# An integer matmul stage spread over its two neighbours, and another split of the convolution's taps

### What does this kernel compute?

```python
x = x + L0_attn(layernorm(x))
x = x + L0_xattn(layernorm(x), ctx)     # 16 heads, 154 keys
x = x + L0_ffn(layernorm(x), rhs)       # the integer stage
x = x + L1_attn(layernorm(x))           # gated linear attention
x = x + L1_xattn(layernorm(x), ctx, mask)
x = x + L1_ffn(layernorm(x))            # ternary weights, convolution of 3 taps

def L0_ffn(lhs, rhs):
    lhs_scale = max(amax(abs(lhs), axis=2), 1e-12) / 127
    rhs_scale = max(amax(abs(rhs), axis=0), 1e-12) / 127
    q_lhs, q_rhs = round(lhs / lhs_scale), round(rhs / rhs_scale)
    return (q_lhs @ q_rhs) * lhs_scale * rhs_scale

def L1_ffn(x):
    h = bit_linear(x, w1)                # activations on 255 levels, weights on 3
    h = silu(depthwise_conv1d(h, conv_w) + conv_b)
    return bit_linear(h, w2)             # scale of a weight: mean(abs(w))
```

### What was edited?

`int8_stage` is gone. Its blocks 0 to 2 become steps Iq (turn), Jq (multiply; scale and add), sq (moments), Rq (reciprocal root) in the first cross-attention, each behind a named step of the list; aq sums the weights' absolute values there. Block 3 is quantised (yq, zq), turned, multiplied and added in the gated stage's head, where Mq and mq make the ternary weights' scales. The head's lists get another order. Several buffers of the gated stage and of the mask are lent from others that are free, and the integer buffers are allocated once for the whole kernel. In the last stage `BN_TAPS` goes from 4 to 2 and the lists get another order.

```diff
+XA_ADDED = {
+    "PE": {("T", 1, 7): "I0", ("T", 2, 7): "J0 I1", ("W", 2, 7): "J1 I2", ("O", 3, 6): "J2"},
+    "ACT": {("r", 0, 0): "a0", ("r", 1, 2): "a1", ("T", 1, 7): "I0", ("T", 2, 7): "I1", ("N", 0, 7): "I2 R0 R1 R2"},
+    "DVE": {("N", 0, 6): "J0 s0", ("N", 0, 7): "J1 s1", ("O", 3, 6): "J2 s2"},
+}
...
+def integer_product(nc, R, dve, n, ps, at, sc, own, count, signal):
+
+    for s in range(SUB):
+        ins = nc.vector.scalar_tensor_tensor(sc[:, s * D:(s + 1) * D], ps[:, at + s // 2, s % 2 * D:(s % 2 + 1) * D],
+                                             R.sc[:, n * SUB + s:n * SUB + s + 1], R.wrow[:, :], ALU.mult, ALU.mult)
+    ins.then_inc(own, 1)
+    dve.wait_ge(own, count)
+    nc.vector.tensor_tensor(R.x[:, tokens(n, 0, SUB)], sc[:, 0:SUB * D], R.x[:, tokens(n, 0, SUB)], ALU.add).then_inc(signal, 1)
...
+                elif st == "Jq":
+                    dve.wait_ge(i_out, n + 1)
+                    dve.wait_ge(i_done, n)
+                    integer_product(nc, R, dve, n, ps, bank(st, n, u), i_sc, i_own, n + 1, i_done)
+                elif st == "sq":
+                    dve.wait_ge(i_done, n + 1)
+                    dve.wait_ge(moments_ready, NB - 1)
+                    added.begin(n, 1)
+                    block_stats(nc, R, added, carrier, i_moments, n)
...
-def int8_stage(nc, R):
...
 GLA_HEAD = {
-    "PE": "Xb0 Xa0 Xa1 Xb1 F0 Xa2 Xb2 H0 L0 F1 H1 L1 H2 H3 F2 H4 Xb3 H5 Xa3 H6 H7 H8 L2 H9 F3 H10 L3 H11 H12 H13 H14 H15",
-    "DVE": "N0 p0 N1 N2 z0 y0 N3 z1 y1 g0 g1 z2 y2 z3 y3 g2 g3",
-    "ACT": "xb0 xa0 p0 xa1 xa2 xb1 f0 h0 f1 xb2 h1 h2 n0 n1 l0 l1 h3 h4 f2 xb3 xa3 h5 h6 h7 h8 f3 h9 h10 n2 l2 n3 h11 h12 h13 h14 h15 l3",
+    "PE": "Xb0 Xa0 Xa1 Xb1 F0 Xa2 Xb2 H0 L0 F1 Iq3 H1 L1 H2 H3 Jq3 H4 F2 H5 Mq0 H6 H7 H8 L2 H9 H10 Xb3 Xa3 H11 F3 L3 H12 H13 H14 H15",
+    "DVE": "N0 p0 N1 yq3 N2 zq3 z0 y0 jq3 sq3 z1 y1 N3 g0 g1 mq0 z2 y2 z3 y3 g2 g3",
+    "ACT": "xb0 xa0 p0 xa1 xa2 xb1 f0 f1 xb2 iq3 h0 h1 h2 n0 n1 l0 l1 rq3 h3 h4 f2 h5 h6 h7 h8 h9 h10 xb3 xa3 h11 f3 n2 l2 n3 l3 h12 h13 h14 h15",
 }
...
+            elif st == "Jq":
+                heads = -(-heads // 2) * 2
+                bank[st, n], heads = heads % 8, heads + 2
+                uses = (bank[st, n], bank[st, n] + 1)
...
 BN_BODY = {
-    "PE": "K@3+1 B@2+2 V-10 h1-0 C1-1 A@0+2 Q-8 C0-1 h0-0 R-5",
-    "ACT": "s0-4 n-8 b@3+2 t-10 s1-3 a@1+2 r-8",
-    "DVE": "l@0+0 e1-1 y@1+3 d1-2 d0-2 e0-1 z@1+3 m-6 v-10",
+    "PE": "V-10 B@3+2 C1-2 K@1+0 h0-0 C0-2 R-6 Q-8 h1-0 A@1+2",
+    "ACT": "b@3+2 r-8 n-7 a@1+2 s1-2 t-8 s0-2",
+    "DVE": "l@2+0 d1-3 e0-1 y@1+3 z@3+3 d0-3 m-7 e1-1 v-10",
 }
 BN_TURNS = NB * SUB
-BN_TAPS = 4
+BN_TAPS = 2
```

More of the change, by code:

```diff
@@ L385, in front_stage @@
         vp, vd = [sb(f"v{n}", 2 * VP) for n in range(2)], [sb(f"vd{n}", D) for n in range(2)]
-        a = [sb("a0", 4 * 512), R.t["bw1"]]
+        a = [R.xq[:, :].bitcast(F32), R.t["bw1"]]
         ot, ynew, state, upd = sb("ot", D), [sb(f"ynew{n}", D) for n in range(2)], sb("state", KD * 2 * DH), sb("upd", KD * 2 * DH)
@@ L818, in _, with integer_turn, integer_matmul @@
             block_rstd(nc, R, act, logs_ready, 0, NB - 1)
+def integer_turn(nc, R, n, ps, at, signal):
+    for k in range(KD):
+        for s in range(SUB):
+            ins = nc.tensor.transpose(ps[:, at, :].bitcast(BF16)[:, (k * SUB + s) * P:(k * SUB + s + 1) * P], R.xq[:, (n * SUB + s) * D + k * P:(n * SUB + s) * D + (k + 1) * P],
+                                      R.ident_b[:, :])
+    ins.then_inc(signal, 1)
+def integer_matmul(nc, R, xt, ps, at, signal):
+    for s in range(SUB):
+        for k in range(KD):
+            ins = nc.tensor.matmul(ps[:, at + s // 2, s % 2 * D:(s % 2 + 1) * D], xt[:, k * BLK + s * P:k * BLK + (s + 1) * P],
+                                   R.wq[:, k * D:(k + 1) * D], start=(k == 0), stop=(k == KD - 1))
+    ins.then_inc(signal, 1)
+def integer_product(nc, R, dve, n, ps, at, sc, own, count, signal):
+    for s in range(SUB):
+        ins = nc.vector.scalar_tensor_tensor(sc[:, s * D:(s + 1) * D], ps[:, at + s // 2, s % 2 * D:(s % 2 + 1) * D],
[3 more added lines that the diff above has]
+    nc.vector.tensor_tensor(R.x[:, tokens(n, 0, SUB)], sc[:, 0:SUB * D], R.x[:, tokens(n, 0, SUB)], ALU.add).then_inc(signal, 1)
 ROW0 = (0, MT[0], MT[0] + MT[1])
@@ L858, in xattn_order @@
             order.append((st, i if st in "XQOxSr" else n, 2 * i + half))
+            if layer == 0:
+                order += [(add[0] + "q", int(add[1]), int(add[1])) for add in XA_ADDED[engine].get(order[-1], "").split()]
             if (engine, st, i) == ("DVE", "x", 0):
@@ L884, in xattn_stage @@
          e_ready, w_done, rd_own, rd_ready, o_saved, out_ready, x_done, mask_ready, mask_own, cut_ready, parts_own, tail_own,
-         cleared, carrier, moments_ready, logs_ready, rstd_ready, quant_own, quantised, late_own, late_made, late_logs, late_rstd) = (
+         cleared, carrier, moments_ready, logs_ready, rstd_ready, quant_own, quantised, late_own, late_made, late_logs, late_rstd,
+         i_turned, i_saved, i_out, i_own, i_done, i_tail, i_moments, i_logs, sums_own) = (
             sem(n) for n in "xn_ready turned xt_saved q_ready q_saved k_ready k_saved v_ready v_saved "
@@ L888, in xattn_stage @@
             "e_ready w_done rd_own rd_ready o_saved out_ready x_done mask_ready mask_own cut_ready parts_own tail_own "
-            "cleared carrier moments_ready logs_ready rstd_ready quant_own quantised late_own late_made late_logs late_rstd".split())
+            "cleared carrier moments_ready logs_ready rstd_ready quant_own quantised late_own late_made late_logs late_rstd "
+            "i_turned i_saved i_out i_own i_done i_tail i_moments i_logs sums_own".split())
         xn, xt = sb("xn", SUB * D), sb("xt", KD * BLK)
@@ L901, in xattn_stage @@
             pen = [sb(f"pen{n}", 8 * 2 * PAIR, BF16) for n in range(3)]
+            i_xt, i_sc, sizes = [xt[:, :].bitcast(BF16)[:, n * KD * BLK:(n + 1) * KD * BLK] for n in range(2)], xn, R.xq[:, 2 * SUB * D:]
         else:
             mb, mf, far = sb("mb", NT // B * PAIR, BF16), sb("mf", NT // B * CTX), sb("far", NT // B * CTX)
-            cap, cap_u = sb("cap", 2 * T, BF16), sb("cap_u", 2 * T, BF16)
+            cap, cap_u = [R.t[n][:, :].bitcast(BF16) for n in ("gWv", "gWg")]
         ps = ctx.enter_context(nc.psum_tensor(L + "ps", [P, 8, 512], F32))
@@ L931, in xattn_stage @@
             else:
-                uses = [((st, n, u, 0), {"X": (xt_saved, n + 1), "Q": (q_saved, n + 1), "O": (x_done, n + 1), "P": (mt_saved, u + 1), "K": (k_saved, 1),
+                uses = [((st, n, u, 0), {"Iq": (i_saved, n + 1), "Jq": (i_own, n + 1), "X": (xt_saved, n + 1), "Q": (q_saved, n + 1), "O": (x_done, n + 1), "P": (mt_saved, u + 1), "K": (k_saved, 1),
                                          "V": (v_saved, n + 1), "M": (max_made, u * 8 + n + 1), "W": (o_saved, u + 1)}[st])]
@@ L948, in _ @@
         def _(dve):
-            shifts, tail, quant = Chain(dve, parts_own), Chain(dve, tail_own), Chain(dve, quant_own)
+            shifts, tail, quant, added = Chain(dve, parts_own), Chain(dve, tail_own), Chain(dve, quant_own), Chain(dve, i_tail)
             def zeros(u, m):
@@ L1043, in _ @@
                     dve.wait_ge(rstd_ready, n + 1)
+                    if layer == 0 and n == 2:
+                        dve.wait_ge(sums_own, 2)
                     quantise(nc, R, dve, quant, n, "yz".index(st), 1e-12 if layer == 0 else 1e-5, n, quantised)
+                elif st == "Jq":
[7 more added lines that the diff above has]
+                    block_stats(nc, R, added, carrier, i_moments, n)
         @block.gpsimd
@@ L1156, in _ @@
                     ins.then_inc(out_ready, 1)
+                elif st == "Iq":
+                    pe.wait_ge(quantised, n + 1)
+                    wait_free(pe, st, n, u)
+                    integer_turn(nc, R, n, ps, bank(st, n, u), i_turned)
+                elif st == "Jq":
+                    pe.wait_ge(i_saved, n + 1)
+                    wait_free(pe, st, n, u)
+                    integer_matmul(nc, R, i_xt[n % 2], ps, bank(st, n, u), i_out)
         @block.scalar
@@ L1197, in _ @@
                     block_rstd(nc, R, act, logs_ready, n).then_inc(rstd_ready, 1)
-def int8_stage(nc, R):
[L1202 to L1300, removed]
-                    act.wait_ge(R.s_b, 16 * len(LENT))
[L1302 to L1308, removed]
-                act.wait_ge(moments_ready, i + 1)
-                block_rstd(nc, R, act, logs_ready, i)
@@ new lines, in _ @@
+                elif st == "aq":
+                    act.wait_ge(R.s_b, 16 * len(LENT))
+                    act.wait_ge(sums_own, n)
+                    nc.scalar.activation(sizes, W[f"bw{n + 1}"][:, :], ACT.Abs, accum_out=R.wsum[:, n:n + 1]).then_inc(sums_own, 1)
+                elif st == "Iq":
+                    act.wait_ge(i_turned, n + 1)
+                    act.wait_ge(i_out, max(n - 1, 0))
```

(75 more changed lines are left out.)

### What did one profiled run look like?

The page is one execution under the profiler, slowest core; times in us unless marked ns, Lnnn a source line. Parts: engine busy times, 40 slices in busy tenths (PEclk is TensorE's granted clock), DMA queues, the critical chain, the costliest instruction groups (busy, mean ns, idle before and its releaser), DMA issues. The chain is left out here.

```text
span 937.0 us, 18866 instructions
## 1 busy us (share of the span) xinstructions
PE 842.5 (90%) x6849; PEld 527.8 (56%) x6858; DVE 655.6 (70%) x2295; ACT 396.8 (42%) x780; POOL 51.3 (5%) x56
## 2 busy tenths in 40 slices
PE   3999997997799999972999999997999998899996
PEld 2666776884355444541547778785435344355665
DVE  6776775347886888839535546567887797878885
ACT  1444353222143434523674343442154443446777
POOL 2231221000000000000000000004000000000000
PEclk8899999999899999986899999999899998999999
DMA  9600002000000000000000000000000000000002
GB/s 334 214 2 2 2 3 91 1 0 1 1 2 1 2 1 2 1 1 0 1 1 2 1 2 1 1 2 1 1 2 1 1 2 1 1 1 1 1 24 68
DMA packets 11947, 18.21 MB, mean 19 GB/s; under 512 B 2640, under 2 KB 8400, under 8 KB 11472
## 3 DMA queue, kind: packets, MB, share of 16 engines
q1 hardware_dynamic: 11856, 17.00, 5.1%
HBM read 14.90 MB, written 2.10 MB: 18 GB/s over the span
## 5 line engine op out<-in xcount | busy, mean ns | idle before, releaser
L1186 ACT ACTIVATE xa_w<-xa_ps 103x1024 f32<-103x1024 f32 (+1 forms) x96 | 92.5, 1021 | 84.8 <-PE xa_ps L1132 65.1
L1101 PE MATMUL xa_ps<-xa_kb,xa_qt 32*128 32x308 f32 x512 | 78.6, 481 | 10.0 <-DVE xa_mx L968 5.2
L968 DVE CUSTOM_DVE_ANT_0 xa_junk<-xa_ps,xa_far 128x154 bf16<-128x154 f32 x256 | 63.5, 312 | 17.2 <-PE xa_ps L1101 17.1
L955 DVE TENSOR_SCALAR xa_pen<-xa_ps 128x616 bf16<-128x616 f32 x64 | 50.8, 794 | 25.5 <-PE xa_ps L1101 25.4
L968 DVE CUSTOM_DVE_ANT_0 xa_junk<-xa_ps,xa_pen 128x154 bf16<-128x154 f32 x256 | 66.0, 313 | 2.2
L1116 PE MATMUL xa_ps<-xa_qt,xa_kb 32*103 32x512 f32 (+1 forms) x384 | 57.7, 630 | 4.3 <-ACT xa_w L1186 2.7
L1101 PEld LDWEIGHTS xa_ps<-xa_kb,xa_qt 32*128 32x128 f32 x512 | 33.6, 188 | 46.6 <-issue 39.8
L1911 PE MATMUL bn_ps<-bn_hs,diag 128*128 128x512 f32 x112 | 53.2, 598 | 1.7 <-issue 1.7
L1146 PE MATMUL xa_ps<-xa_w,xa_vb 103*32 103x512 f32 (+1 forms) x384 | 50.6, 596 | 0.4
L1146 PE MATMUL xa_ps<-xa_w,w_den_rows 103*32 103x512 f32 (+1 forms) x384 | 50.2, 592 | 0.0
L968 DVE DVE_READ_ACCUMULATOR2_ANT xa_mx<- 128x1 f32 x512 | 42.0, 82 | 0.0
(11 more groups left out here) (285 smaller groups left out, 1741.7 us busy)
## 6 DMA issues: line engine op xcount, KB each, us to landing
x_res<-in_x SPq DMA_DIRECT2D x4, 512.0 KB, 5.4
w_bw<-in_bw SPq DMA_DIRECT2D x2, 1024.0 KB, 5.9
out_x<-x_res SPq DMA_DIRECT2D x4, 512.0 KB, 2.9
w_w<-in_w SPq DMA_DIRECT2D x2, 512.0 KB, 6.2
w_decay<-in_decay SPq DMA_DIRECT2D x1, 1024.0 KB, 8.0
w_ctx<-in_ctx SPq DMA_DIRECT2D x1, 616.0 KB, 9.2
w_x_wq<-in_x_wq SPq DMA_DIRECT2D x2, 256.0 KB, 7.7
w_x_wk<-in_x_wk SPq DMA_DIRECT2D x2, 256.0 KB, 7.7
```

Source lines behind the costliest of these rows:

```text
L955: nc.vector.tensor_scalar(pen[u % 3][:, m * 2 * PAIR:(m + 1) * 2 * PAIR].rearrange("p (g k) -> p g k", g=2), ps[:, at:at + 2, 0:PAIR], 0.0 ...
L968: ins = nc.vector.tensor_tensor_reduce(junk[:, at * CTX:(at + 1) * CTX], ps[:, bank("M", m, u) + h // 2, off:off + CTX], mask, 1.0, -3e38, ...
L1101: ins = nc.tensor.matmul(ps[:, bank(st, n, u) + g, 0:PAIR], qt[i % 2][r, kk * BLK + s * P:kk * BLK + (s + 1) * P], kb[b][kk][r, :], start= ...
L1186: nc.scalar.activation(w[(u * 3 + n) % 5][0:MT[n], h * 2 * BLK:(h + 1) * 2 * BLK].rearrange("p (g n) -> p g n", g=2), ps[0:MT[n], at:at + ...
```

### How long did it take before?

| what | value |
|---|---|
| time, median of 3 runs | 936.38 us (936.02 to 936.77) |
| profiled execution: its own time, its span | 938.9 us, 937.0 us |
| mean granted TensorE clock | 0.960 |
| busy share PE, DVE, ACT | 90%, 70%, 42% |
| the integer stage, 416.0 to 443.2 us: PE, DVE, ACT busy | 9.11, 23.48, 9.90 of 27.20 us |
| granted TensorE clock in it | 0.65 |
| head of the gated stage, 450 to 460 us: PE, DVE, ACT busy | 10.00, 4.87, 4.91 us |
| a block of the integer stage on DVE: product, addition, moments | 1.66 + 1.22 + 1.40 + 0.38 us |
| quantising one block on DVE | 1.38 + 1.22 + 0.17 + 0.18 + 1.14 + 0.69 us |

### What was expected?

VectorE was taken to set the pace around the change, TensorE to be dense from about 450 us, and the two about level in the last stage. 936.4 - 9 - 3 gave about 924 us, range 915 to 931.

### Did it help?

Faster: a run takes 0.98% less time than it did.

| | before | after |
|---|---|---|
| median | 936.15 us (9 runs) | 927.54 us (925.99 to 932.56, 9 runs) |
| ratio, 95% interval | | 0.9902 (0.9876 to 0.9928) |
| profiled execution: time, span | 938.9, 937.0 us | 926.48, 924.7 us |
| busy PE, DVE, ACT | 842.5, 655.6, 396.8 us | 829.3, 662.3, 396.8 us |
| mean granted TensorE clock | 0.960 | 0.968 |

A forecast was written before the change was run, and what follows sets the result against it.

The forecast's parts named there:

- The gated stage starts near 423.5 us, 20 us sooner: Gated stage's first normalisation: moving most of the integer stage away starts it near 423.5 us instead of 443.36 us.
- What was to stay: Before the gated stage: blocks 1 and 2 at 4.7 us each, the 1.2 us addition and the crossing, about 12 us.
- The turns and products set ahead of the last weighted sums: First cross-attention: some 2.3 us of TensorE work for blocks 0 and 1, placed where TensorE has no slack.
- Block 3's quantisation delays the third block's turn by 1.5 us: Gated stage's head: quantising block 3 there makes the third block's turn about 1.5 us later, giving back part of the gain.
- Gate product H4 waits 6 us for a bank, with a slower clock behind it: Gated stage's head: TensorE stands some 6 us (2.9 + 1.8 + 1.2) because z1, behind jq3 and sq3, frees H4's bank late.
- About 9 of the 20 us are left behind the head: Gated stage: after the giving back and 2 us of added matmuls, about 9 us of the 20 remain.
- the added matmuls: Gated stage's head: added TensorE work put at 2 us, part of what is given back of the 20 us.
- The last stage gives 3 us of TensorE's 7, because VectorE comes level with it: Last stage: eight taps moved take 7 us off TensorE and add 6 us to VectorE, leaving them about level: 3 us gained.
- the lower bound of 0.43 us: Last stage: a TensorE tap was priced as two passes of 0.43 to 0.48 us each.
- the way to a slow end, at every turn: Last stage: new order makes both engines wait at each of 16 turns, 14 us lost, kernel 938 us; slower had chance 0.04.
- The sum: Whole kernel: 936.4 us less 9 for the gated stage and 3 for the last stage, about 924 us.

### Why the forecast of 924 us was nearly right, and where it was not

The kernel took 927.54 us, inside the range given (915 to 931). The main cause of the gain is the overlap of the integer stage: the gated stage's first normalisation starts 20.3 us sooner in the trace (443.36 to 423.03 us), and 8.1 us of that are left at the first step behind its head (486.34 to 478.29 us). With the last stage put back to what it was, the integer part alone made the kernel 7.5 us faster by the ratio (931.01 us, ratio 0.9920, 0.9895 to 0.9945).

**The gated stage starts near 423.5 us, 20 us sooner.** It started at 423.03. What was to stay, put at about 12 us, took 12.5 (410.51 to 423.03 us). The turns and products set ahead of the last weighted sums, put at 2.3 us, moved the last normalisation of the cross-attention from 408.56 to 410.51 us, by 1.95. The output product that follows ran in 3.72 instead of 5.41 us, at a granted clock of 1.00 instead of 0.75 to 0.79 and behind 0.77 instead of 2.19 us of idle time. It won nothing here: it was done at 414.98 us, and VectorE, busy with block 1, came to its addition only at 416.05.

**Block 3's quantisation delays the third block's turn by 1.5 us.** The lead fell from 20.3 to 18.8 us there.

**Gate product H4 waits 6 us for a bank, with a slower clock behind it.** The bank comes free when VectorE has read the decay logits in it (z1), and z1 stood behind block 3's product, addition and moments (jq3, sq3). TensorE stood for 6.12 us, and H4's four passes then took 3.78 us instead of the 1.88 that they take without the wait. With z1 put ahead of jq3 in VectorE's list, and nothing else changed, H4 did not wait and the head ended 7.0 us sooner (471.31 us). In the median that swap gave 6.3 us in the pair of kernels that ran side by side (927.66 to 921.40 us), and less, 3.7 us, where the two ran in different sessions. So about a third of the 20 us was given away by the order of one list, and not by the added work itself.

The granted clock was 0.66 in the 6.06 us behind the wait and 1.00 in the stretch after that. This agrees with the Trainium skill, page "TensorE: Matmul & The Clock Gate", section "HAM oscillation — how this bites in real kernels", which says that a TensorE left waiting for long starts again throttled. The Trainium skill's page "Perfetto Trace Analysis", section "Matmuls", advises to rotate independent groups through PSUM banks so that reading one overlaps the next; the banks did rotate here, and the 6.12 us came from the place of the reader in its engine's list.

**About 9 of the 20 us are left behind the head.** 8.1 were. The rest of the giving back, some 5 us, is still there with the swap: 1.5 us for the third block's turn, the added matmuls, and waits of 1.2 us (a gate's reader behind block 3's root) and 0.5 us.

**The last stage gives 3 us of TensorE's 7, because VectorE comes level with it.** The stage took 115.1 instead of 117.8 us, 2.7 less, but this is the step that failed: the size came out by luck, from two other terms. With the new split and the lists as before the stage took 113.2 us, so the split alone gave 4.5. VectorE did come near level (37.49 of 40 us after the whole change), but TensorE hardly waited for it behind the stage's start: in the middle of the stage it was still busy for 39.50 of 40 us. Its busy time fell by 5.9 us under the old lists (108.09 to 102.18), and it stood 1.4 us longer, for which the stage's first 10 us account (3.41 instead of 1.49 us); why the busy time fell by less than 7 is not traced. (The groups of before give 0.475 us a pass, 53.2 us over 112, so 7.6 us for the sixteen; the lower bound of 0.43 us that the forecast used stands in none of the rows it named.) The second term is the new order of the lists, which the forecast put at nothing and named only as the way to a slow end, at every turn. It took 1.8 us back, once with and once without the swap in the gated stage's head: 1.0 us gained up to the ninth transpose, 2.8 lost in the end, where ScalarE sets the pace (29.26 instead of 26.43 us). With the new lists and the old split the end was again 29.26 us and the stage 121.3 us. Why the end is longer is only argued: ScalarE has 22.11 instead of 20.44 us of work left in it, and the new list turns the convolution's result (R) six turns behind instead of five. In the median of the kernel these 1.8 us do not show.

**The sum.** The steps in the trace give 8.1 + 2.7 = 10.8 us; the ratio gives 9.2 us (6.7 to 11.6). The difference lies within that interval and is not traced further. The gain that was forecast, 12 us, lies just above the interval. The median's distance to the forecast, 3.5 us, is about half the range of the runs of one kernel (926.0 to 932.6 us).

### What carries over to other kernels?

When work is moved into a neighbour's idle time, lay the engines' lists side by side with the PSUM banks written in: a step that waits for the moved work must not stand ahead of one that frees a bank for the next matmul. Cut a stage into its steady part and its end before you price a new order, since here the taps taken off TensorE paid only in the steady part, while the new order gained 1.0 us there and lost 2.8 in the end. And compare kernels that are a few us apart by runs made side by side, not by two profiled executions.

### What was not expected of the hardware?

The second cross-attention has the same number of instructions on TensorE, VectorE and ScalarE in all seven traces, and VectorE and ScalarE are equally long busy in it, but it took 179.20, 179.21, 180.00, 180.76, 182.08, 182.12 and 182.15 us. The mean granted clock was 0.97 in the two shortest and 0.95 in the three longest. In the kernel with z1 ahead of jq3 the clock fell to 0.66 in the third 10 us of the stage, where after the whole change it stayed at 1.00. The swap is not what makes the stage long, since the kernel with the last stage put back, which lacks the swap, is among the three longest (182.08 us). In the nine timed runs of the changed kernel, too, the mean granted clock differs: 0.961 in the slowest (932.56 us), 0.969 in the fastest (925.99 us). The Trainium skill, page "TensorE: Matmul & The Clock Gate", section "What's actually happening", calls the number of matmuls at the lower clock, there at the start of a kernel, run-variable for one and the same kernel; a spread from run to run is here too, but no run shows where in the kernel it starts. The stage's spread of 3 us is as large as the last stage's whole part in this change, so the end times of two profiles alone could not have settled that part.
